# Adaptive layer norm, causal attention and feed forward: an opening in a new order, with added clock-keeping matmuls

**Profile.** One profiled execution on the slowest core, in us unless ns is written; L12 is line 12 of the kernel. 1 busy time (PEld: TensorE's weight loads), 2 busy tenths in 40 slices (PEclk: granted clock), 3 DMA queues, 4 the chain that ended last, 5 costly groups with the idle time before them and its releaser, 6 DMA issues.

```text
span 296.7 us, 6375 instructions; the slowest of 8 cores (292.1 to 296.7 us)
## 1 busy us (share of the span) xinstructions
PE 273.2 (92%) x2091; PEld 124.8 (42%) x2091; DVE 253.2 (85%) x784; ACT 202.0 (68%) x419; POOL 118.6 (40%) x161
## 2 busy tenths in 40 slices
PE   0797988899999999999999999999999998999995
PEld 0775442544543244424432234343333422554574
DVE  5636898999999999999999999999998999145792
ACT  2123326578379888698798898997878796787321
POOL 4140205334952462428043087351130345347631
PEclk9999789999999999999999999999999999999999
DMA  6905825605436141452533462314124131002004
GB/s 135 316 20 156 258 59 182 159 4 152 127 108 143 59 143 44 117 136 86 144 101 71 112 198 84 113 40 116 53 68 133 38 109 38 19 23 93 0 2 141
DMA packets 29461, 30.41 MB, mean 103 GB/s; under 512 B 7028, under 2 KB 24436, under 8 KB 29428
## 3 DMA queue, kind: packets, MB, share of 16 engines
q1 hardware_dynamic: 28404, 29.21, 34.2%
q10 hardware_dynamic: 1024, 0.79, 0.8%
HBM read 17.55 MB, written 10.60 MB: 95 GB/s over the span
## 4 chain that ended last, share of the span: by engine, by line
PE 49%; DVE 32%; issue 8%; DMA 5%; ACT 2%; POOL 1%; ACTq 1%; SPq 1%; DVEq 0%; POOLq 0%
PE ps_out L706 13%; DVE scratch L1141 13%; PE ps_exp L675 9%; DVE mx_low L1148 9%; PE ps_max L656 7%; PE ps_max L756 6%; DMA o_rden<-reciprocals 2%; DMA hT_c<-in_wmod 2%; PE ps_exp L747 2%; ACT probs L976 2%; PE ps_exp L734 2%; PE ps_exp L717 1%; PE ps_max L789 1%; DVE o_num L1274 1%; PE ps_exp L878 1%
## 5 line engine op out<-in xcount | busy, mean ns | idle before, releaser
L976 ACT ACTIVATE probs<-ps_exp 128x512 f32<-128x512 f32 (+2 forms) x320 | 157.0, 560 | 26.8 <-PE ps_exp L675 24.7
L1141 DVE CUSTOM_DVE_ANT_0 scratch<-ps_max,causal 128x128 bf16<-128x128 f32 (+3 forms) x256 | 109.6, 485 | 3.8 <-PE ps_max L656 3.6
L706 PE MATMUL ps_out<-probs,v_ones 128*32 128x512 f32 (+3 forms) x768 | 77.9, 484 | 0.2 <-ACT o_raw L990 0.2
L1148 DVE TENSOR_REDUCE mx_low<-ps_max 128x2 f32<-128x1024 f32 x64 | 76.1, 1216 | 1.2 <-PE ps_max L656 0.8
L675 PE MATMUL ps_exp<-q_stack,k_stack 64*128 64x512 f16 (+3 forms) x384 | 75.6, 329 | 1.3 <-ACT probs L976 0.5
L656 PE MATMUL ps_max<-k_stack,q_stack 62*128 62x512 f16 (+3 forms) x384 | 66.5, 332 | 5.1 <-DVE mx L1141 3.4
L1393 POOL TENSOR_SCALAR_AFFINE_SELECT probs<-probs 128x512 f32<-128x512 f32 x64 | 41.4, 653 | 69.6 <-ACT probs L976 69.6
L675 PEld LDWEIGHTS ps_exp<-q_stack,k_stack 64*128 64x128 f16 x384 | 24.3, 94 | 58.2 <-ACT probs L976 41.9
L656 PEld LDWEIGHTS ps_max<-k_stack,q_stack 62*128 62x128 f16 x384 | 19.0, 94 | 36.2 <-DVE mx L1141 14.7
L706 PEld LDWEIGHTS ps_out<-probs,v_ones 128*32 128x32 f32 x768 | 16.6, 108 | 25.0 <-issue 18.5
L1427 POOL TENSOR_TENSOR stage<-stage 128x512 f16<-128x512 f32 x12 | 14.1, 1176 | 25.3 <-ACT stage L1068 25.3
(11 more groups left out here) (118 smaller groups left out, 295.4 us busy)
## 6 DMA issues: line engine op xcount, KB each, us to landing
qk_parts<-stage SPq DMA_DIRECT2D x36, 128.0 KB, 2.5
outputs<-o_raw SPq DMA_DIRECT2D x14, 256.0 KB, 2.4
xa<-in_x SPq DMA_DIRECT2D x6, 512.0 KB, 5.7
q_stack<-qk_parts SPq DMA_DIRECT2D x12, 192.0 KB, 3.5
k_stack<-qk_parts SPq DMA_DIRECT2D x12, 192.0 KB, 3.5
w<-in_w SPq DMA_DIRECT2D x2, 1024.0 KB, 7.2
o_num<-outputs SPq DMA_DIRECT2D x14, 128.0 KB
o_rden<-reciprocals SPq DMA_DIRECT2D x14, 128.0 KB
```

What stands on the lines that cost most here:

```text
L706: last = nc.tensor.matmul(bank[32 * h:32 * h + 32, first:end], v_ones[:, b, j, at:at + 32], probs[:, n % RING, h, first - HALF + width:end ...
L976: nc.scalar.activation(probs[:, n % RING, at:4:2, 0:width] if heads > 1 else probs[:, n % RING, at, 0:width], act_bank("E", i)[:, 0:heads ...
L1141: ins = nc.vector.tensor_tensor_reduce(scratch[:, first // 2, x, at:at + width], ps_max[:, first + x, at:at + width], causal[:, HALF - wid ...
L1148: nc.vector.tensor_reduce(mx_low[:, p % 2, :, evens[0], t], ps_max[:, first:first + 2, 0:width], AX_X, ALU.max).then_inc(dve_read, 1)
```

**Timings so far.**

| | before |
|---|---|
| time, median of 3 | 298.77 us (297.84 to 299.1) |
| profiled execution: its own time | 298.39 us |
| profiled execution: span of its slowest core (core 1) | 296.7 us |
| spans of the 8 cores | 292.1 to 296.7 us |
| mean granted TensorE clock of the cores | 0.988 (core 1), 0.993 to 0.994 (the others) |
| PE busy | 273.2 us (92%) |
| DVE busy | 253.2 us (85%) |
| ACT busy | 202.0 us (68%) |
| POOL busy | 118.6 us (40%) |
| chain that ended last | PE 49%, DVE 32%, issue 8%, DMA 5% |

**Computes.**

```python
def attn(x, WQ, WK, WV, WO):            # 16 heads of 16 channels, S = 1024, D = 256
    Q, K, V = heads(x @ WQ.T), heads(x @ WK.T), heads(x @ WV.T)
    scores = einsum('bhqd,bhkd->bhqk', Q, K) / sqrt(16)
    scores = where(causal, scores, -1e9)
    e = exp(scores - max(scores, -1))
    out = einsum('bhqk,bhkd->bhqd', e / sum(e, -1), V)
    return join_heads(out) @ WO.T

mod = (silu(c) @ wmod).reshape(16, 6, 1, 256)        # sa, ca, ga, sb, cb, gb
ga, gb = sign(ga) * max(abs(ga), 0.25), sign(gb) * max(abs(gb), 0.25)
h = layernorm(x) * (1 + ca) + sa
x = x + ga * attn(h)
h = layernorm(x) * (1 + cb) + sb
x = x + gb * ((h @ W1.T + b1) @ W2.T + b2)
```

**Modification.** The opening is rewritten. 22 matmuls on zeros run ahead of the modulation matmuls, two behind them, and three in place of four behind the transposes. The first tokens are transposed in pairs of tiles, each pair as soon as it is normalised. `project_early` takes 512 columns in a matmul where it took 256, and its first one waits for the first half of the channels alone. The eight transfers of pass 0 are issued five on SyncE's queue and three on ScalarE's (before: four and four), ScalarE's in between its own copies. Four of the six weight splits move from behind the early parts to a place ahead of them on VectorE, and the statistics of the second tokens are spread between the parts. Two clock-keeping matmuls stand before each score job 2 to 9, up to the first V. All the written orders are new; the gate matmuls (G) and the first two score jobs now stand ahead of the transposes of the next tokens (a).

```diff
@@ -94,34 +94,34 @@
 EXP_END = [sum(len(exp_slots(i)) for i in range(n + 1)) for n in range(STEPS)]
 
 PE_ORDER = """
-aaGNMMvMMvMMvNvrmNEENqqNEENqqNEqqNEEVrNEENvvNMEEGMEEMEVEEMEMVEENvvVrENEEMqqMEEVEENEMVEEMEVVrENEE
...
+GMNaMvMNMvMMaNrvvNmMEEqqEEMMqqqqNEMEVrEENvvMENGMEEENVEENEVMEENvvrVENEEMEqqEEMVENEEVNEEEMVVrEEMEE
...
 """
 ACT_ORDER = """
-dXHdXXdHXXXXXXXXhXXhXXXXXXXXXXXXXXXXXXXXXXXoXXXXXXXXXXXoXhXhXXXXXXXXXXXXHXXXXXoXXXHXXXXXXXXoXXXX
...
+dXdXXHXHXdXXXXXXhXhXXXXXXhXXXXXXXXXXXXXXXoXXXXXXXXXXXXXXoXhXXXXXXXXXXXHXXXXoXXHXXXXXXXXXXXXoXXXX
...
 """
 DVE_ORDER = """
-BBBRRRRRRxRnBBRgBxRxRRRRgRnRRRxRRRRRnRRXRRRnRRRRRxxRxRgRRgxRRRnRRRRRRRiRRiRRRXRRRRnRRgRiRtRRRgRR
...
+RRRRRRRnxxRRBRxBRgRgxRRnRRRxRRRRRRnRXxRRRnRRRRRgRRxgRRxiRRRRnRRRRRRRiRXRRRitRRRRiRRnRRRgRRRtRRRR
...
 """
 POOL_ORDER = """
-ZZLLlklZkkZkIkkkkkkNllkgZkZgkLkkLkIlNlkLkkkLdllkkkkZdZgllgkklgkkkJkkkOkkklAkkkkkkkkdkkkkkdkkkkkk
...
+LLZZlklZkkkkZkkkklIkNZklkZLkZkkkLgZINlglkgkLkkLdlglkkkkdllklkgkkJkklkkOkkkkdkkkkAkkkkkkkkdkkkkkk
...
 """
 SP_ORDER = """
-dWdxWndWssnqlnoWxUnoWusspRupnloqipojisRjnpiosluijpuqnjssisolpnsqiqUjnlRsouqnupunosuojnopinlopiuu
...
+xddWWnxdssnqlnWRUnospopsWiunqWoploiupsijnqjjisjsopnuuslsopqsRqnlilsuiuRoUnjjnsunlRponpqouinpioup
...
 """
 
 
@@ -186,6 +186,7 @@
 EARLY_CHUNKS = 4
 FIRST_PASSES = 4
 FIRST_LOADED = 16 * 8
+FILLED_UNITS = range(2, 10)
 
 
 def low_count(i):
@@ -401,7 +402,9 @@
 
         block = ctx.enter_context(nc.Block())
 
-        def load_first(queue, p, m):
+        HEADS_OF_PASS = [(e, x) for e in range(2) for x in range(2)]
+
+        def load_first(queue, p, m, heads=HEADS_OF_PASS):
 
             i = 2 * (p // 2) + m
             queue.wait_ge(early_low, i + 1)
@@ -410,11 +413,10 @@
                 queue.wait_ge(zeros_set, 1)
             else:
                 queue.wait_ge(queries_zeroed, 1)
-            for e in range(2):
-                for x in range(2):
-                    rows = slice(64 * x, 64 * x + TERMS)
-                    dst = k_stack[rows, p, e, 0:HALF] if m else q_stack[rows, p, e, :]
-                    queue.dma_start(dst, first_parts[4 * (p % 2) + 2 * e + x:P:8, i]).then_inc(first_loaded[p], 16)
+            for e, x in heads:
+                rows = slice(64 * x, 64 * x + TERMS)
+                dst = k_stack[rows, p, e, 0:HALF] if m else q_stack[rows, p, e, :]
+                queue.dma_start(dst, first_parts[4 * (p % 2) + 2 * e + x:P:8, i]).then_inc(first_loaded[p], 16)
 
         def first_parts_read(queue, pair):
 
@@ -592,7 +594,8 @@
             sp.dma_start(w_whole[:, 2], wv.rearrange("(p h) n -> p h n", p=P)).then_inc(wv_loaded, 16)
             sp.dma_start(wmod_rest, wmod.rearrange("(h p) n -> p h n", p=P)[:, :, 2 * D:]).then_inc(modb_loaded, 16)
             fill_units(0)
-            load_query(0)
+            load_first(sp, 0, 0, HEADS_OF_PASS[:3])
+            load_first(sp, 0, 1, HEADS_OF_PASS[2:])
             work = {"s": (store_parts, 4), "l": (load_keys, 0), "q": (load_queries, 0), "n": (move_maxima, 0), "o": (move_output, 0),
                     "u": (move_numerators, 0), "p": (load_denominators, 0), "i": (store_reciprocals, 0),
                     "j": (spread_reciprocals, 0), "x": (load_x, 2), "R": (load_residual, 0), "O": (store_out, 0),
@@ -717,22 +720,28 @@
                     last = nc.tensor.transpose(bank[:, P * t:P * t + P], src[:, t, channels], ident[:, :])
                 return last
 
+            def transpose_first(pair):
+
+                pe.wait_ge(a_normed, pair + 1)
+                for dh in range(DH):
+                    for t in (2 * pair, 2 * pair + 1):
+                        last = nc.tensor.transpose(aT_bank(dh)[:, P * t:P * t + P], xa[:, 0, t, dh:D:DH], ident[:, :])
+                    if pair == 1:
+                        last.then_inc(aT_ps, 1)
+
             def transpose_a(i):
                 half, dh = divmod(i, 2)
                 pe.wait_ge(a_normed, 2 * half + 2)
-                if half == 0:
-                    transpose_rows(xa[:, 0], slice(dh, D, DH), aT_bank(i)).then_inc(aT_ps, 1)
-                else:
-                    take_act_bank("a", i)
-                    transpose_rows(xa[:, half % 2], slice(dh, D, DH), aT_bank(i)).then_inc(act_filled, 1)
+                take_act_bank("a", i)
+                transpose_rows(xa[:, half % 2], slice(dh, D, DH), aT_bank(i)).then_inc(act_filled, 1)
 
             def project_early(i):
                 m, oh = i % 2, i // 2
-                pe.wait_ge(aT_ev, 2)
-                for cols in (half_rows(0), half_rows(1)):
-                    for dh in range(DH):
-                        last = nc.tensor.matmul(qk_bank(i)[:, cols], w_whole[:, m, dh, P * oh:P * oh + P],
-                                                hT_first[:, dh, cols], start=(dh == 0), stop=(dh == DH - 1))
+                for dh in range(DH):
+                    if i == 0:
+                        pe.wait_ge(aT_ev, dh + 1)
+                    last = nc.tensor.matmul(qk_bank(i), w_whole[:, m, dh, P * oh:P * oh + P], hT_first[:, dh, :],
+                                            start=(dh == 0), stop=(dh == DH - 1))
                 last.then_inc(qk_ps, 1)
 
             def project_qk(i, piece):
@@ -905,19 +914,31 @@
             short = (w_split[:, 0, 0, 0, 0:P], w_split[:, 0, 0].rearrange("p h n -> p (h n)"))
 
 
+            zeros = (scratch[:, 0, 0, 0:P], scratch[:, 0, 0, :])
+            pe.wait_ge(warm_ready, 1)
+            keep_clock_up(16, ps_out[:, :], *zeros)
+            pe.wait_ge(a_stats, 1)
+            keep_clock_up(6, ps_out[:, :], *zeros)
             pe.wait_ge(moda_loaded, 16)
             pe.wait_ge(silu_step, 3)
             modulation(0)
+            keep_clock_up(2, ps_out[:, :], *zeros)
             pe.wait_ge(consts_ready, 2)
-            for i in range(2):
-                transpose_a(i)
-            pe.wait_ge(warm_ready, 1)
-            keep_clock_up(4, ps_out[:, :], scratch[:, 0, 0, 0:P], scratch[:, 0, 0, :])
+            for pair in range(2):
+                transpose_first(pair)
+            keep_clock_up(3, ps_out[:, :], *zeros)
             pe.wait_ge(qkw_loaded, 32)
             for i in range(EARLY_CHUNKS):
                 project_early(i)
 
+            values_begun = False
             for job, item, piece in PE_JOBS:
+                if job in "MN" and item in FILLED_UNITS and not values_begun:
+                    if item == FILLED_UNITS[0]:
+                        pe.wait_ge(early_low, EARLY_CHUNKS)
+                        pe.wait_ge(w_hi, 1)
+                    keep_clock_up(2, ps_out[:, :], *short)
+                values_begun = values_begun or job == "V"
                 if job == "M":
                     scores_for_max(item, (0, 1))
                 elif job == "N":
@@ -1096,10 +1117,12 @@
             nc.scalar.activation(c_exp[:, :, :], c_sb[:, :, :], ACT.Exp, scale=-1.0).then_inc(cexp_done, 1)
             for i in range(2):
                 modulate_a(i)
-            for i in range(EARLY_CHUNKS):
+            high_part(0)
+            load_first(act, 0, 0, HEADS_OF_PASS[3:])
+            high_part(1)
+            load_first(act, 0, 1, HEADS_OF_PASS[:2])
+            for i in range(2, EARLY_CHUNKS):
                 high_part(i)
-                if i == 1:
-                    load_first(act, 0, 1)
             reads = {"E": exp, "r": copy_maxima, "a": modulate_a, "q": copy_qk, "v": copy_v, "c": modulate_c, "P": copy_ff,
                      "T": modulate_last, "G": copy_gates}
             slot, outputs, tokens, chunks, ends, firsts = 0, 0, 2, EARLY_CHUNKS, 0, 1
@@ -1329,12 +1352,18 @@
                 nc.vector.memset(per_head[:, :, :, 16:17], 1.0)
                 nc.vector.memset(v_ones[:, b, :, HEADS * VW:], 0.0).then_inc(ones_ready, 1)
             nc.vector.memset(ones, 1.0).then_inc(bias_step, 1)
-            start_norm_a(1)
-            for i in range(2):
-                low_part(i)
+            for i in (0, 1, 3, 4):
+                split_weights(i)
+            low_part(0)
+            for t in range(2):
+                row_stats(0, 1, t)
+            low_part(1)
+            for t in range(2, HT):
+                row_stats(0, 1, t)
+            norm_mean_var(0, 1)
+            low_part(2)
             finish_norm_a(1)
-            for i in range(2, 4):
-                low_part(i)
+            low_part(3)
             dve.wait_ge(consts_ready, 3)
             reads = {"M": row_max, "w": attention_residual, "f": feed_forward_residual, "m": modulation_columns,
                      "z": divide_last}
@@ -1367,7 +1396,7 @@
                     clamp_gates(*divmod(gate_steps, 3))
                     gate_steps += 1
                 elif job == "B":
-                    split_weights(splits)
+                    split_weights(2 + 3 * splits)
                     splits += 1
                 elif job == "S":
                     tiles_of = (2 * last_stats, 2 * last_stats + 2)```
```

(31 more changed lines are left out.)

**Estimate beforehand.** One dependent chain bounds the opening, with VectorE and TensorE busy nearly all the time behind it. Opening savings of 5.5 us and a net minus 0.6 us from splits, fillers and moved transposes give 4.9 us less: 293.9 us, range 290.3 to 297.5.

**Effect.** Run time went down by 0.73%.

The changed kernel takes 296.73 us (median of 8), the kernel before 298.53 us (median of 8). The ratio is 0.9927, with a 95% interval of 0.9907 to 0.9947: a gain of 2.2 us (1.6 to 2.8), where 4.9 us had been forecast. The ratio leaves out one of the eight executions of the changed kernel, which took 333.65 us with one die at a lower clock; the median does not, which is why the two medians lie only 1.8 us apart.

What follows compares the result with a forecast made beforehand.

Steps and rivals of the forecast that it cites:

- One chain of modulation, transposes, projections, splits and transfers: Up to the first scores, about 28.4 us on the slowest core: dependent steps set the time; savings should reach the end.
- Fillers ahead: Clock-keeping matmuls before the modulation (3.57 us, judged at the lower clock level): estimated to save 1.4 us on it.
- transposes in pairs and the fillers behind them: Between modulation and early projections: transposes (1.8 us) and four fillers (1.71 us) together estimated to save 1.5 us.
- Larger projections: Early projections: the first 16 matmuls took 4.73 us, 3.8 at the pace of the last 8, saving 0.9 us.
- transfers on two queues: First-pass transfers: four issued in a row on ScalarE's queue at about 0.63 us; splitting them saves half, 1.2 us.
- the gate matmuls moved forward: Right before the first scores: 1.97 us of matmuls move into a wait; VectorE lets only about 0.5 us count.
- Splits moved ahead: Weight splits on VectorE (0.64 us each): moving them takes about 1 us out of its busy stretch.
- Fillers in the first maxima: 16 clock-keeping matmuls cost 3.4 us of TensorE, half counted, and may win back 1 us of VectorE's waits.
- the transposes moved behind the first scores: Transposes of the next tokens on TensorE: moving them costs 0.9 us at the higher clock level.

**Why the gain was real and less than half the forecast.**

The main cause: the forecast counted time on the path of TensorE to its first scores, and what carries over to the end is when VectorE begins its row maxima. The first scores came 3.8 us earlier on the mean of the cores (26.9 to 23.1 us), the first row maximum 2.1 us (27.2 to 25.1 us), and from there to the end each kernel needed about the same (267.5 and 266.9 us). Work put in shows which of the two counts. With 1.67 us of matmuls added ahead of the first scores the kernel took 296.73 us, 0.9940 of the kernel before (the changed kernel: 0.9927, so 0.4 us, inside the noise). With 1.8 us of VectorE's work added ahead of the first row maximum it took 298.27 us on the same chip, 1.0003 of the kernel before: the whole gain was gone.

Point by point, by what the forecast said:

- *One chain of modulation, transposes, projections, splits and transfers sets the time up to the first scores, and time taken there reaches the end.* The chain was right for the kernel before, where VectorE waited 0.39 us for the first scores on every core and began 0.4 us behind them. It no longer holds after the change: VectorE begins its maxima 2.0 us behind the first scores and waits for none of them. This is the step that failed. It took 1.7 us off the gain (4.6 us at the first scores and 2.9 us at the first maximum, both from the start of the modulation).
- *Fillers ahead save 1.4 us on the modulation, and 1.5 us come from transposes in pairs and the fillers behind them.* The mechanism held: the modulation went from 3.57 us to 1.93 us on an undelayed core. With the early fillers taken out again it took 3.57 us and the kernel 297.94 us, so they are worth 1.5 us. The size of both together was off on the mean: from the start of the modulation to the start of the projections it took 6.8 us before and 4.9 us after, 1.9 us less and not 2.9. This is the term that was too large, by 1.0 us. Three cores without an early half-clock stretch gained 2.5 to 2.7 us there, the five with one 0.5 to 1.8 us. The Trainium skill ("TensorE: Matmul & The Clock Gate", Part 1) says that the default state is throttled and activity releases it, and (in the same page, "A second HAM failure mode") that short idle times between groups of matmuls made the clock of one kernel swing. The trace agrees with the first: the speed came with the fillers. It agrees with the second on core 7, where the speed went again behind waits of 1.47 and 1.03 us.
- *Larger projections save 0.9 us, transfers on two queues 1.2 us, the gate matmuls moved forward 0.5 us.* On TensorE these three came to 2.7 us (from the start of the projections to the first scores 11.7 us before, 9.0 us after), as forecast. To the first row maximum they came to 1.0 us (12.1 to 11.1 us). The forecast held VectorE against the gate matmuls alone, and should have held it against the sum. With the transfers put back the kernel took 298.13 us, 0.5% more, so they are worth 1.5 us in the time, near their term. The way there was another: without the split over two queues TensorE stood for them (3.05 us on core 0) and the first scores came 2.5 us later, of which 1.0 us reached the first maximum, and the work behind it took 2.1 us longer. That leaves 0.2 us of the 2.7 us for the other two, so their sizes are not shown one by one. The Trainium skill ("DMA: Bandwidth & Descriptors", Rules for kernel authors) says that spreading transfers over engines saves issue time of the sequencers and no bandwidth; no run here tells the two apart.
- *Splits moved ahead take 1 us out of VectorE's busy stretch.* The direction held: they went into time in which VectorE waited. The size was not measured. With all four splits between the low parts and the first row maximum the kernel took 298.95 us, 2.6 us more, as they then delay VectorE and stop TensorE too; but the kernel before had only two of the four there.
- *Fillers in the first maxima cost 1.7 us of TensorE that counts and win back 1 us.* Neither shows: without them the kernel took 296.68 us. The granted clock was lower (0.988 against 0.993 on the mean) and the time did not follow: core 0 ran some 10 us at half clock while VectorE was busy all the time. The 0.9 us that the forecast took for the transposes moved behind the first scores was not tried alone.
- *The kernel's slowest core.* The forecast was summed on core 1, the worst of the eight before, and its span did fall by 5.2 us. But the metric takes the worst core of the changed kernel. Over the seven executions that count in the ratio the mean core took 291.8 us and the slowest 294.8 us. The kernel before, in later executions on four chips, took 294.2 to 294.8 and 296.3 to 297.0 us. So the mean core gained 2.4 to 3.0 us and the slowest 1.5 to 2.2 us. In the profiled execution it was core 7, whose transfers came late and whose clock then fell. That the early waits cause the falls of the clock was not tried alone. On core 7 they stand right before it, but core 6 fell behind a single wait of 0.46 us, and core 5 kept its clock behind one of 0.60 us, so the length of a wait does not decide it alone.

The parts do not add. With the early fillers taken out, the splits set late or the transfers put back, the time rose by 1.5, 2.6 and 1.5 us, 5.6 us in all, and the whole change gives 2.2. The new opening with the old orders took 302.87 us and the old opening with the new orders 302.08 us, both slower than the kernel before. Each shows a part out of place that makes TensorE wait at about 25 us, and all eight cores of each then have a half-clock stretch. In the first, GpSimd's two fills ran at the same time as VectorE's normalisation, which took 3.08 us and not 1.38; in the second, TensorE stood 2.4 to 4.0 us for transfers, and the splits stood late. So neither says what the orders behind the opening are worth, and that stays open: from the third output copy to the last the changed kernel takes 189.9 us and the kernel before 188.5 us, with different amounts of work left.

**What to carry to other kernels.**

When a chain is shortened, read beside it every engine that joins it at its end, and count the gain only up to the time at which that engine is free. Here VectorE leaves the chain behind the projections and meets it again at the first scores. Time taken out ahead of the fork (modulation, transposes) moves both. Time taken out behind it (transfers, gate matmuls) counts only as far as VectorE waits where they meet, and that was 0.39 us; beyond it VectorE's own work has to become shorter as well. To find which of two engines sets the end, load each with the same small amount of work at the same place on the same chip: it is an easier edit than taking work away, and it answers with one number each. Look also at what the edit moved besides: when an order of one engine is put back, another engine's order may now meet it. A forecast for a metric of the slowest core is summed on the mean core, and the spread is forecast by itself.

**What the runs showed of the hardware.**

The clock of TensorE can fall early in a kernel that keeps it busy from 1.2 us on. On core 7 it fell to 1.2 GHz at 12 us, behind two waits of 1.47 and 1.03 us with matmuls between them; before the change no core had a fall before 32 us. A delay of VectorE can cost more than its own length where TensorE waits for it: with 1.8 us of instructions added the kernel took 2.3 us more (some 1.2 to 3.3) and its mean core 2.9 us more (294.7 and 291.8), and all eight cores had half their clock for a while behind the wait. That the clock makes the difference was not tried alone. Half a clock cost nothing where TensorE was not the limit: one core ran so for some 10 us, and from its first row maximum to its end it took 266.8 us, as the same core of the changed kernel did. An instruction of VectorE can be held up by GpSimd's work: one normalisation of 128x256 took 2.11 to 2.13 us and not 0.41 while GpSimd filled two tensors with zeros (0.94 us each), on all eight cores alike. In both parents, where the fills and the normalisation do not overlap, the four normalisations took 1.36 to 1.38 us on every core; no run moved the fills alone.
